# GRU with an int8 FFN on one core: the order of two groups of products on TensorE in even time steps

## The chip, the cores and the metric

One core of a Trainium2 chip runs the whole kernel. The metric is the device time of one execution in microseconds. Three runs of the kernel before took 710.51 to 711.59 us, median 711.34.

## The reference

A GRU runs over T = 64 time steps with a batch of B = 64 and a width of D = 512, all in float32. Each new state then goes through a linear layer with per-token int8 quantization, and the result is added to the input:

```python
def cell(h, x):
    gi = x @ W_ih + b_ih
    gh = h @ W_hh + b_hh
    i_r, i_z, i_n = jnp.split(gi, 3, axis=-1)
    h_r, h_z, h_n = jnp.split(gh, 3, axis=-1)
    r = jax.nn.sigmoid(i_r + h_r)
    z = jax.nn.sigmoid(i_z + h_z)
    n = jnp.tanh(i_n + r * h_n)
    h_new = (1.0 - z) * n + z * h
    return (h_new, h_new)
...
q, in_scale = per_token_quant_int8(hs)
acc = jnp.einsum('bsk,nk->bsn', q, weight, preferred_element_type=jnp.int32)
out = acc.astype(jnp.float32) * in_scale * w_scale[:, 0] + bias
x = x + out.astype(jnp.float16)
```

## The kernel before, in words

Each time step depends on the state of the one before. TensorE has three kinds of product to do, and they are laid out in a written order within each step.

**Recurrence.** h_products (L511) multiplies the transposed state hT with W_hh in float32. The batch has 64 rows, so the 128 columns of the array are used as two halves of 64 (tiles of 128x64): the two halves of the gate columns run side by side. A step has 16 records into ps_rz (L518) and 16 into ps_n (L523).

**gi.** x @ W_ih does not depend on the state. It is computed for two time steps at once (a "pair", 128 tokens), one pair or two ahead. Each float32 operand is split into a high and a low part of type fp32r, and three products (hi x hi, lo x hi, hi x lo) are added up for each of K = 4 chunks of the contraction: 12 products for each of the three column groups i (ps_gi_rz0, ps_gi_rz1, ps_gi_n), 36 for a pair. gi_matmuls(p, ps, i, k_range) (L487, products at L497) issues three products for each k. The chunks are spread over the two steps of a pair to fill TensorE while the other engines work on the gates.

**FFN.** ffn_products(p) (L534, products at L540) multiplies the quantized states q of pair p, as bfloat16, with the weights: four products of 128x512. It waits for q_ready and for acc_scaled_ready of the pair before, and works two pairs behind the recurrence.

The body of the loop (L587) has four steps, and the whole runs as two trips written out, a hardware loop, and the last trip written out. An even step (t2 == 0) issues on TensorE: the recurrence; gi group 1 of the next pair, last k (three products, which complete gi_done[1]); FFN of pair - 2; gi group 2, first three k (nine products); then it waits for h (h_ready, L610), transposes the new state (transpose_h, L505), and issues the last three products of group 2, while ScalarE copies the transposed state to SBUF (L282) for the next recurrence. An odd step issues: the recurrence; a transpose of the inverse scales (L532); 18 products of the pair after next; the wait for h; the transposes; three more products.

VectorE, for each step: copies of finished gi groups into SBUF (take_gi, L338: group 0 in even steps, groups 1 and 2 in odd ones), quantization (L391 to L400, even steps) or scaling of the FFN result (L408, odd steps), then the gates: rz_pre (L436), the row maximum, hn_b (L441), r_hn (L445), n_pre (L448), omz_n (L457), h (L460). ScalarE does the sigmoid (L298), the tanh (L300) and two copies; GpSimd z*h and 1 - z (L259), the low part of x, and the last steps of the output. SyncE issues the loads and stores.

Of the kernel before, what the change touches and what calls it, by code (L numbers as in the profile page):

```python
# [6 lines left out]
def gru_int8_kernel(nc, x_cols, x, cond, W_ih, W_hh, b_ih, b_hh, weight_t, w_scale, ffn_bias, out):  # L7
# [22 lines left out]
    with ctx:  # L30
# [92 lines left out]
        def wait(eng, semaphore, count):  # L123

            if not (isinstance(count, int) and count <= 0):
                eng.wait_ge(semaphore, count)
# [4 lines left out]
        def is_last(trip):  # L131

            return isinstance(trip, int) and trip == TRIPS - 1

        def is_pair(p):

            return not isinstance(p, int) or 0 <= p < PAIRS
# [346 lines left out]
        def _(pe):  # L484
            PARTS = ((x_hi, wih_hi), (x_lo, wih_hi), (x_hi, wih_lo))

            def gi_matmuls(p, ps, i, k_range):  # L487

                if not is_pair(p):
                    return  # L490
                if k_range[0] == 0:
                    wait(pe, gi_used[i], p)
                    pe.wait_ge(x_lo_ready, p + 1)
                cols = slice(i * RZ, (i + 1) * RZ)
                for k in k_range:
                    for part, (xs, ws) in enumerate(PARTS):
                        last = pe.matmul(ps_gi[i][:], xs[:, ps, k], ws[:, k, cols],  # L497
                                         start=(k == 0 and part == 0), stop=(k == K - 1 and part == 2))
                if k_range[-1] == K - 1:
                    last.then_inc(gi_done[i], 1)  # L500

            def transpose_h(t_next, buf):

                for j in range(2):
                    last = pe.transpose(ps_hT[:, j * P:(j + 1) * P], h[:, buf, j * P:(j + 1) * P], ident[:])  # L505
                last.then_inc(hT_done, 1)
# [4 lines left out]
            def h_products(slot, first):  # L511


                for i, (j, kh, k) in enumerate(chunks):
                    if first:
                        pe.wait_ge(whh_loaded[k], 16)
                    for half in range(2):
                        last = pe.matmul(ps_rz[half * B:(half + 1) * B, :], hT[:, slot, 2 * j + kh],  # L518
                                         whh[:, k, half * RZ:(half + 1) * RZ], start=(i == 0), stop=(i == K - 1))
                last.then_inc(rz_done, 1)  # L520
                for i, (j, kh, k) in enumerate(chunks):
                    for half in range(2):
                        last = pe.matmul(ps_n[half * B:(half + 1) * B, 0:HALF], hT[:, slot, 2 * j + kh],  # L523
                                         whh[:, k, N0 + half * HALF:N0 + (half + 1) * HALF],
                                         start=(i == 0), stop=(i == K - 1))
                last.then_inc(n_done, 1)

            def transpose_inv(p, nth, cols):

                if is_pair(p):  # L530
                    pe.wait_ge(inv_wide_ready, nth + 1)
                    pe.transpose(cols[:, 0:P], inv_wide[:], ident[:]).then_inc(inv_cols_done, 1)  # L532

            def ffn_products(p):  # L534

                if is_pair(p):
                    pe.wait_ge(q_ready, p + 1)
                    wait(pe, acc_scaled_ready, p)
                    for i, (j, kh, k) in enumerate(chunks):
                        last = pe.matmul(ps_ffn[:], q[:, 2 * j + kh], ffn_w[:, k], start=(i == 0), stop=(i == K - 1))  # L540
                    last.then_inc(ffn_done, 1)
# [45 lines left out]
            def body(trip):  # L587
                for s in range(BODY):
                    t = BODY * trip + s
                    pair, ps, t2 = 2 * trip + s // 2, s // 2, s % 2  # L590
                    pe.wait_ge(hT_ready, t + 1)
                    if isinstance(t, int) and t == 0:
                        pe.wait_ge(biases_ready, 1)
                    h_products(s, isinstance(t, int) and t == 0)

                    if t2 == 0:
                        gi_matmuls(pair + 1, 1 - ps, 1, range(K - 1, K))
                        ffn_products(pair - 2)
                        gi_matmuls(pair + 1, 1 - ps, 2, range(K - 1))
                        if is_last(trip) and s == BODY - 2:  # L600
                            transpose_inv(LAST - 1, LAST - 1, ps_tok)
                    else:
                        if is_last(trip) and s == BODY - 1:
                            ffn_products(LAST - 1)
                            transpose_inv(LAST, LAST, ps_tok)
                        else:
                            transpose_inv(pair - 1, pair - 1, ps_tok)
                        gi_matmuls(pair + 2, ps, 0, range(K))
                        gi_matmuls(pair + 2, ps, 1, range(K - 2))
                    pe.wait_ge(h_ready, t + 1)  # L610
                    transpose_h(t + 1, (s + 1) % 2)

                    if t2 == 0:
                        gi_matmuls(pair + 1, 1 - ps, 2, range(K - 1, K))
                    else:
                        gi_matmuls(pair + 2, ps, 1, range(K - 2, K - 1))
            steps(pe, body)
            transpose_inv(LAST, LAST + 1, ps_gi[0])
            pe.wait_ge(q_ready, LAST + 2)
# [38 lines left out]
```

## Time and profile before

| | before |
|---|---|
| median of three runs | 711.34 us |
| lowest, highest | 710.51, 711.59 us |
| the profiled execution's own time | 709.47 us |
| its span | 707.6 us |
| mean granted TensorE clock | 0.981 |
| busy, share of the span: PE, DVE, POOL, ACT | 97%, 73%, 28%, 17% |

The span runs from the first to the last instruction of one profiled execution. PE is TensorE's products, PEld its weight loads, DVE VectorE, ACT ScalarE, POOL GpSimd, SP SyncE. A granted clock of 1.00 is 2.4 GHz, the lower level is half of it. The ends of products are modelled, so their starts are the firmer reading. A pair of time steps takes about 21 us.

### The profile page before, as it was taken

How to read it: one execution, taken by the hardware profiler on the slowest of the kernel's cores; microseconds unless marked ns; L12 is line 12 of the kernel's file. 1: busy time of each engine (PE TensorE's matmuls, PEld its weight loads, DVE VectorE, ACT ScalarE, POOL GpSimd, SP SyncE). 2: the span in 40 equal slices, each digit the busy share in tenths (PEclk: the TensorE clock that was granted, in tenths of full speed). 3: DMA queues.
4: the chain of work that ended last, by engine and by line, in shares of the span. 5: the costliest groups of instructions: out<-in, count | busy, mean ns of one | idle time of the engine just before them, and what ended most of it. 6: DMA issues, size and time to landing. Idle time of an engine off the chain costs nothing.

```text
span 707.6 us, 10336 instructions
## 1 busy us (share of the span) xinstructions
PE 683.9 (97%) x3521; PEld 380.3 (54%) x3521; DVE 517.9 (73%) x1083; ACT 119.1 (17%) x239; POOL 199.3 (28%) x228
## 2 busy tenths in 40 slices
PE   8999999999999999999999999999999999999782
PEld 5655555555555555555555555555555555555431
DVE  5656877777787777787777777777778777778746
ACT  5211111111111111111111111111111111111110
POOL 1021332223232233233132333223323313233303
PEclk8999999999999999999999999999999999999977
DMA  8410101111101111100111110111110011111012
GB/s 312 171 31 0 30 17 46 45 45 44 44 8 36 44 44 44 44 21 24 44 44 44 44 41 7 41 44 44 44 44 16 28 44 44 44 44 30 0 31 59
DMA packets 18305, 32.56 MB, mean 46 GB/s; under 512 B 2930, under 2 KB 3826, under 8 KB 18292
## 3 DMA queue, kind: packets, MB, share of 16 engines
q1 hardware_dynamic: 18292, 32.40, 15.8%
q8 instruction: 7, 0.11, 0.1%
q14 instruction: 6, 0.05, 0.0%
HBM read 24.00 MB, written 8.39 MB: 46 GB/s over the span
## 4 chain that ended last, share of the span: by engine, by line
PE 87%; DVE 9%; ACT 1%; issue 1%; DMA 1%; SPq 0%; DVEq 0%; ACTq 0%
PE ps_rz L518 33%; PE ps_gi_rz L497 18%; PE ps_n L523 16%; PE ps_gi_n L497 12%; PE ps_ffn L540 4%; PE ps_hT L505 3%; DVE n_pre L448 3%; DVE omz_n L457 2%; DVE r_hn L445 1%; DVE h L460 1%; PE ps_gi_rz L548 1%; DVE hn_b L441 1%; ACT n_gate L300 1%; PE ps_tok L532 1%; DMA bias_rows<-b_hh 1%
## 5 line engine op out<-in xcount | busy, mean ns | idle before, releaser
L518 PE MATMUL ps_rz<-whh,hT 128*64 128x512 f32 x1024 | 237.0, 605 | 1.0 <-ACT hT L282 1.0
L259 POOL TENSOR_TENSOR zh<-rz,h 128x256 f32<-128x256 f32 x64 | 46.9, 733 | 360.1 <-ACT rz L298 360.1
L518 PEld LDWEIGHTS ps_rz<-whh,hT 128*64 128x64 f32 x1024 | 68.6, 138 | 136.4 <-issue 112.5
L436 DVE TENSOR_TENSOR rz_pre<-ps_rz,gi 128x512 f32<-128x512 f32 x64 | 44.3, 692 | 106.1 <-PE ps_rz L518 106.1
L523 PE MATMUL ps_n<-whh,hT 128*64 128x256 f32 x1024 | 121.4, 379 | 0.0
L523 PEld LDWEIGHTS ps_n<-whh,hT 128*64 128x64 f32 x1024 | 73.4, 137 | 64.4 <-issue 36.6
L497 PE MATMUL ps_gi_rz<-wih_hi,x_hi 128*128 128x512 f32 x248 | 105.4, 425 | 0.4 <-DVE gi L338 0.4
L497 PE MATMUL ps_gi_rz<-wih_hi,x_lo 128*128 128x512 f32 x248 | 97.1, 392 | 0.0
L497 PE MATMUL ps_gi_rz<-wih_lo,x_hi 128*128 128x512 f32 x248 | 97.1, 391 | 0.0
L338 DVE TENSOR_TENSOR gi<-ps_gi_rz,bias_rzn 64x512 f32<-64x512 f32 x128 | 88.1, 688 | 6.2 <-PE ps_gi_rz L548 4.0
L298 ACT ACTIVATE rz<-rz_pre 128x512 f32<-128x512 f32 x64 | 40.4, 631 | 289.3 <-DVE rz_pre L436 289.3
L244 POOL TENSOR_TENSOR x_lo<-x_raw,x_hi 128x512 fp32r<-128x512 f32 x32 | 40.8, 1276 | 132.9 <-ACT x_hi L277 132.9
L338 DVE TENSOR_TENSOR gi<-ps_gi_n,bias_rzn 64x256 f32<-64x256 f32 x128 | 54.0, 422 | 15.6 <-PE ps_gi_n L497 14.3
L497 PEld LDWEIGHTS ps_gi_rz<-wih_hi,x_hi 128*128 128x128 f32 x248 | 48.3, 195 | 19.2 <-issue 12.3
L497 PE MATMUL ps_gi_n<-wih_hi,x_hi 128*128 128x512 f32 x124 | 56.8, 458 | 0.0
L448 DVE TENSOR_TENSOR n_pre<-r_hn,gi 128x256 f32<-128x256 f32 x64 | 54.5, 852 | 2.2
L457 DVE TENSOR_TENSOR omz_n<-omz,n_gate 128x256 f32<-128x256 f32 x64 | 40.1, 627 | 18.3 <-ACT n_gate L300 15.5
L497 PEld LDWEIGHTS ps_gi_rz<-wih_lo,x_hi 128*128 128x128 f32 x248 | 46.5, 188 | 10.2
L300 ACT ACTIVATE n_gate<-n_pre 128x256 f32<-128x256 f32 x64 | 26.8, 418 | 144.9 <-DVE n_pre L448 144.9
L497 PEld LDWEIGHTS ps_gi_rz<-wih_hi,x_lo 128*128 128x128 f32 x248 | 46.8, 189 | 6.3
L497 PE MATMUL ps_gi_n<-wih_hi,x_lo 128*128 128x512 f32 x124 | 48.7, 393 | 0.0
L497 PE MATMUL ps_gi_n<-wih_lo,x_hi 128*128 128x512 f32 x124 | 48.6, 392 | 0.0
(74 smaller groups left out, 626.2 us busy)
## 6 DMA issues: line engine op xcount, KB each, us to landing
x_raw<-x_cols SPq DMA_DIRECT2D x32, 256.0 KB, 2.7
x_tok<-x SPq DMA_DIRECT2D x64, 128.0 KB, 2.7
out<-y_tok SPq DMA_DIRECT2D x62, 128.0 KB, 2.3
wih<-W_ih SPq DMA_DIRECT2D x12, 256.0 KB, 5.1
whh<-W_hh SPq DMA_DIRECT2D x4, 768.0 KB, 9.1
ffn_w<-weight_t SPq DMA_DIRECT2D x1, 256.0 KB, 11.6
wscale_row<-w_scale SPq DMA_DIRECT2D x1, 256.0 KB, 11.6
fbias_row<-ffn_bias SPq DMA_DIRECT2D x1, 256.0 KB, 12.2
```

The source lines that it names most:

```text
L244: pool.tensor_tensor(x_lo[:, s], x_raw[:, s], x_hi[:, s].bitcast(F32), ALU.subtract).then_inc(x_lo_ready, 1)
L259: pool.tensor_tensor(zh[:], rz[:, HALF:RZ], h[:, s % 2], ALU.mult).then_inc(zh_ready, 1)
L298: act.activation(rz[:], rz_pre[:], ACT.Sigmoid).then_inc(rz_ready, 1)
L300: act.activation(n_gate[:], n_pre[:], ACT.Tanh).then_inc(n_ready, 1)
L338: last = dve.tensor_tensor(gi[rows, ps, t2, cols], src, bias_rzn[rows, cols], ALU.add)
L436: dve.tensor_tensor(rz_pre[:], ps_rz[:], gi[:, ps, t2, 0:RZ], ALU.add).then_inc(rz_pre_ready, 1)
L448: dve.tensor_tensor(n_pre[:], r_hn[:], gi[:, ps, t2, RZ:], ALU.add).then_inc(n_pre_ready, 1)
L457: dve.tensor_tensor(omz_n[:], omz[:], n_gate[:], ALU.mult).then_inc(omz_n_ready, 1)
L497: last = pe.matmul(ps_gi[i][:], xs[:, ps, k], ws[:, k, cols], start=(k == 0 and part == 0), stop=(k == K - 1 and part == 2))
L518: last = pe.matmul(ps_rz[half * B:(half + 1) * B, :], hT[:, slot, 2 * j + kh], whh[:, k, half * RZ:(half + 1) * RZ], start=(i == 0), stop= ...
L523: last = pe.matmul(ps_n[half * B:(half + 1) * B, 0:HALF], hT[:, slot, 2 * j + kh], whh[:, k, N0 + half * HALF:N0 + (half + 1) * HALF], sta ...
L540: last = pe.matmul(ps_ffn[:], q[:, 2 * j + kh], ffn_w[:, k], start=(i == 0), stop=(i == K - 1))
```

## The change

In even steps the FFN products are issued straight behind the recurrence, and the three gi products behind them.

```diff
                     if t2 == 0:
+                        ffn_products(pair - 2)
                         gi_matmuls(pair + 1, 1 - ps, 1, range(K - 1, K))
-                        ffn_products(pair - 2)
                         gi_matmuls(pair + 1, 1 - ps, 2, range(K - 1))
```

## Rows read from the trace of the kernel before

**Rows 1.** The page, part 1: busy time and share of the span

```profile
PE 683.9 (97%) x3521; PEld 380.3 (54%) x3521; DVE 517.9 (73%) x1083; ACT 119.1 (17%) x239; POOL 199.3 (28%) x228
```

**Rows 2.** The chain of waits, 357 to 368 us: start, us, what

```profile
358.81 3.58 PE ps_rz L518 x16
362.39 1.73 PE ps_n L523 x16
364.12 0.91 PE ps_gi_rz L497 x3
365.02 0.88 PE ps_ffn L540 x4
365.90 2.07 PE ps_gi_n L497 x9
```

**Rows 3.** The timeline: start, us, engine, line, instruction; h and its transposes

```profile
357.19 0.42 DVE L460 TENSOR_TENSOR h<-omz_n,zh 128x256 f32<-128x256 f32 x1
...
357.67 0.20 PEld L505 LDWEIGHTS ps_hT<-ident,h 128*128 128x128 f32 x2 [0.46 <-DVE h L460]
...
366.52 0.42 DVE L460 TENSOR_TENSOR h<-omz_n,zh 128x256 f32<-128x256 f32 x1
...
367.81 0.38 PE L505 MATMUL ps_hT<-ident,h 128*128 128x128 f32 x2
```

**Rows 4.** The timeline of PE, 363.7 to 366.7 us (an even step)

```profile
363.73 0.39 PE L523 MATMUL ps_n<-whh,hT 128*64 128x256 f32 x2
...
364.39 0.40 PE L497 MATMUL ps_gi_rz<-wih_hi,x_lo 128*128 128x512 f32 x1
364.63 0.40 PE L497 MATMUL ps_gi_rz<-wih_lo,x_hi 128*128 128x512 f32 x1
...
365.09 0.59 PE L540 MATMUL ps_ffn<-ffn_w,q 128*128 128x512 bf16 x2
...
365.52 0.38 PE L540 MATMUL ps_ffn<-ffn_w,q 128*128 128x512 bf16 x1
365.97 0.40 PE L497 MATMUL ps_gi_n<-wih_hi,x_lo 128*128 128x512 f32 x1
...
366.67 0.39 PE L497 MATMUL ps_gi_n<-wih_hi,x_lo 128*128 128x512 f32 x1
```

**Rows 5.** The timeline of PE and PEld, last even and last odd step

```profile
679.89 0.38 PE L523 MATMUL ps_n<-whh,hT 128*64 128x256 f32 x2
...
680.43 0.59 PE L540 MATMUL ps_ffn<-ffn_w,q 128*128 128x512 bf16 x2
...
690.54 0.38 PE L523 MATMUL ps_n<-whh,hT 128*64 128x256 f32 x2
...
691.08 0.10 PEld L540 LDWEIGHTS ps_ffn<-ffn_w,q 128*128 128x128 bf16 x1
```

**Rows 6.** Who waited for whom, PEld: us in total, times, longest

```profile
PEld ps_gi_rz L497 <- issue: 12.3, 32, 0.4
...
PEld ps_ffn L540 <- issue: 8.9, 31, 0.4
```

**Rows 7.** Weight loads of ps_ffn and ps_gi_n: ns min/median/max

```profile
L540 PEld LDWEIGHTS ps_ffn<-ffn_w,q x124: 95/98/101, 71.7 to 691.3; 128*128 128x128 bf16 x124
...
L497 PEld LDWEIGHTS ps_gi_n<-wih_hi,x_hi x124: 187/188/190, 31.6 to 661.4; 128*128 128x128 f32 x124
```

**Rows 8.** The timeline of DVE: q, the copy of gi, rz_pre

```profile
360.25 0.43 DVE L400 TENSOR_SCALAR q<-rounded 128x512 bf16<-128x512 f32 x1
...
366.98 1.39 DVE L338 TENSOR_TENSOR gi<-ps_gi_rz,bias_rzn 64x512 f32<-64x512 f32 x2
...
351.60 0.69 DVE L436 TENSOR_TENSOR rz_pre<-ps_rz,gi 128x512 f32<-128x512 f32 x1 [1.08 <-PE ps_rz L518]
```

**Rows 9.** Windows, 689 to 692 us: busy (x) by engine, PEclk, DMA, GB/s

```profile
689.00:692.00 3.00, 2.89 (x22) 1.29 (x18) 2.33 (x7) 0.63 (x1) 1.25 (x2) 1.00 0.00 0
```

**Rows 10.** The chain of waits at the end of the kernel

```profile
673.08 5.46 PE ps_rz L518 x16
```

## The prediction

> **What bounds the kernel now.** I read the views from coarse to fine. The page's busy times have TensorE at 97% of the span [rows 1], so even the order of its work can cost time. Next I read the chain of waits over an even step in the steady part [rows 2]. In the even step nothing but TensorE stands on it: recurrence (ps_rz, ps_n), three ps_gi_rz products, four FFN products, nine ps_gi_n products, then the transposes of h. The number to see is that three ps_gi_rz products take 0.91 us there, while nine ps_gi_n take 2.07, or 0.23 each. Three at 0.23 would be 0.69, so about 0.22 us is lost where the recurrence hands over to gi. Four FFN products take 0.88, 0.22 each, and the nine behind them show no loss.
>
> Whether time taken from TensorE reaches the end depends on the transposes of h, so I read when h is written and when they start [rows 3]. In the even step h is finished at 366.52 + 0.42 = 366.94 and the transposes start at 367.81: TensorE is 0.87 us late and h waits for it. In the odd step h is finished at 357.19 + 0.42 = 357.61, and the weight load of the transposes starts at 357.67 after 0.46 us of idle time charged to h: there the gate chain on VectorE and ScalarE ends last. The change touches even steps only, which is the kind where TensorE is last.
>
> **What the change moves.** One call moves past one other. No instruction, DMA or semaphore is added or removed, and no queue but TensorE's changes its order. It matters only in even steps that have both parts. ffn_products(pair - 2) needs pair 2 or more, gi_matmuls(pair + 1) needs pair 30 or less. That leaves 29 of the 64 steps.
>
> **The main term, piece by piece.** I compare the stretch from the start of the last pair of recurrence products to the start of the second ps_gi_n product. I take the second product behind each hand-over, because the start of a first one is modelled: it is shown as 0.50 or 0.58 us long, and the delay shows in the next start.
> Before: 365.97 - 363.73 = 2.24 us [rows 4].
> After, four pieces:
> (a) Last recurrence pair to second FFN product. The steady steps do not have this, but two steps at the end (pair 31, and the last step of all) already run FFN right behind the recurrence: 680.43 - 679.89 = 0.54, and again 691.08 - 690.54 = 0.54, where the weight load marks the start [rows 5]. The same hand-over to gi takes 364.39 - 363.73 = 0.66.
> (b) Second to fourth FFN product: 365.52 - 365.09 = 0.43 [rows 4].
> (c) Fourth FFN product to second gi product: 365.97 - 365.52 = 0.45 [rows 4], two products' worth, so this hand-over is free. I take it for ps_gi_rz too: same operand types, shapes and weight load.
> (d) Three more gi products: 366.67 - 365.97 = 0.70 [rows 4]. The hand-over from ps_gi_rz to ps_gi_n inside it now meets the two semaphore waits that stood behind FFN; both were satisfied there at no visible cost.
> Sum 0.54 + 0.43 + 0.45 + 0.70 = 2.12. The saving is 2.24 - 2.12 = 0.12 us a step, about 0.02 either way since each reading is rounded to 0.01. Times 29 this is **3.5 us**.
>
> That it repeats I read from the idle times of the weight loads [rows 6]: ps_gi_rz idles 12.3 us over 32 times, 0.38 each, and ps_ffn 8.9 us over 31, or 29 at 0.28 and two at 0.39. So the first FFN load still waits 0.39 behind the recurrence; what differs is the load after that wait. It takes 98 ns for an FFN tile and 188 ns for a gi tile [rows 7], a difference of 0.09 us, and behind an FFN or gi product the 188 ns lie beside a product of 0.22 us. The change therefore puts the short load in the place where a load can't be hidden. By that explanation alone the saving would be 0.09 x 29 = 2.6 us; the two hand-overs measured as wholes say 0.12, which I take, and 0.09 stays as an inner bound.
> The Trainium skill ("TensorE: Matmul & The Clock Gate", Weight-path perf modes) says that the fast weight load is used for 128 weights of a type other than FP32. By that rule the 98 ns against 188 ns are lasting properties of the two types, which the trace agrees with.
>
> **Waits that the move could create.** FFN now starts about 0.9 us earlier in the step, three gi products ahead of its old place. It waits for q, finished at 360.25 + 0.43 = 360.68, over 3 us before the recurrence ends at about 364.1 [rows 2, 8]: free. It also waits for acc_scaled of the pair before, written in the odd step before that: free. The other side is the three ps_gi_rz products, now about 0.88 - 0.12 = 0.76 us later. They complete gi_done[1], for which VectorE's copy waits at the head of the next odd step. It starts at 366.98 [rows 8], after h. The last of the three would end near 364.63 + 0.40 + 0.76 = 365.8 [rows 4], so about 1.2 us is left: free. If that cover were gone, every microsecond beyond it would delay rz_pre of the odd step, behind 1.1 us of VectorE's idle time there (it sits idle for 1.08 us before rz_pre at 351.60) [rows 8]. FFN's result is used only after the copies in that step, so its earlier end triggers nothing.
>
> The even step's 0.87 us of lateness shrinks to 0.75, so h is not yet last. The odd step is measured from its own recurrence: its wait for h neither grows nor shrinks.
>
> **The sum.** The profiled execution took 709.47 us, with a span of 707.6. 709.47 - 3.5 = 706.0. The median of the runs is 711.34, which is 1.87 above that execution, so I carry the same 1.87 over: **707.9 us**.
>
> **Rivals.**
> First, a hand-over from the recurrence has one price whatever comes next, and the 0.12 belongs to the ends, where TensorE has just idled. It would give 711.3. For it: both FFN rows are from the end, where TensorE has waited and the recurrence at 673.08 runs slower than usual [rows 10]. Against it: around the second of them the granted clock was 1.00, the upper level of 2.4 GHz [rows 9], and 188 against 98 ns is a visible reason.
> The Trainium skill ("TensorEngine Tiling (Array Packing)", Key Properties) says that changing the tiling mode drains TensorE, and the recurrence's tiles are 128x64 where gi and FFN have 128x128. By that rule alone either order pays the same and this rival's 711.3 would come out; the trace agrees as far as the idle time ahead of the load goes, 0.38 and 0.39 us [rows 6], and has the load itself on top.
>
> Second, slower: the hand-over from FFN to ps_gi_rz is not free as the one to ps_gi_n is, since it resumes an accumulation begun a step earlier. The most a hand-over costs in these rows is the 0.22 us behind the recurrence. Then each step gains 0.12 and loses 0.22, net 0.10 x 29 = 2.9 us: 714.2. It decides from a cost of 0.12 per hand-over. Against it: nine ps_gi_n products behind FFN lose nothing, and the operand types are the same.
>
> Third, the gain is made and partly given back: some work that runs by its own clock (a DMA, GpSimd beside VectorE) lands worse in the odd step, whose chain is last by only some tenths of a microsecond. Half lost: 711.34 - 1.7 = 709.6.
>
> Fourth, the tail. The recurrence at 673.08 takes 5.46 us where 3.58 is usual [rows 2, 10], because the granted clock was at its lower level (1.2 GHz) for part of it after TensorE had waited for h. An earlier arrival at that point can shift how much runs at the lower level, by up to about 1.9 us in either direction; nothing in the trace says which, so it goes into the range and not into the sum.
>
> That the change doesn't do what it says can't well be: two calls with separate tiles are exchanged, in the order in which the code issues them.
>
> **How the numbers follow.** About 0.2% (1.4 us) is what a measurement can tell from no change. Forecast 0.72; one price for all 0.11; FFN to ps_gi_rz costs extra 0.04; partly given back 0.13. Faster: the forecast, nearly all of it, and most of the third case, 0.82. Same: most of the first rival and the rest of the third, 0.13. Slower: the second rival and a bad tail on top of no gain, 0.05. Range: the low end is 707.9 less 1.4 for the tail and the rounding of 0.02 x 29, so 706.5. The high end is half the gain, 709.6, plus 0.7 of tail and scatter, so 710.3. It leaves out the rivals without a gain.
>
> **What would show it.** In the chain of the changed kernel an even step should read: four FFN products about 0.99 us, three ps_gi_rz about 0.69, nine ps_gi_n 2.07. The sum of the three is 3.86 before [rows 2] and should be near 3.75. The idle time ahead of ps_ffn's weight load should be 0.39 us 31 times (12 us in all), and that ahead of ps_gi_rz should shrink to the few steps without FFN. The wait for h in odd steps should be as before, and VectorE should have no new wait for ps_gi_rz. The forecast is wrong if ps_gi_rz behind FFN takes over 0.75, if FFN takes over 1.05, or if these are right and odd steps grow.

## The result, and the profile after

| | before | after |
|---|---|---|
| median in the first comparison | 710.51 us (7 executions, 708.02 to 711.59) | 704.54 us (7 executions, 704.00 to 708.45) |
| ratio, 95% interval | | 0.9935 [0.9909, 0.9961] |
| the profiled execution's own time | 709.47 us | 708.45 us |
| its span | 707.6 us | 706.6 us |
| second comparison, further executions | 707.45 us (35 executions, 704.94 to 711.95) | 704.59 us (12 executions, 701.28 to 708.78) |
| ratio, 95% interval | | 0.996 [0.9933, 0.9987] |

The change makes the kernel faster, by between 0.1% and 0.9% if both intervals are taken together. The forecast was 3.5 us, which on 707.45 us is a ratio of 0.9951; both intervals hold it. The forecast time did not come out: 704.54 us lies under the low end of 706.5. Of the same change, the medians of the first comparison show 6.0 us, those of the second 2.9, and the two profiled executions 1.0. What the change itself does and what an execution happens to do have to be kept apart here.

The chain of waits after, over the same steps as [rows 2] (start, us, what):

```profile
358.17 0.44 PE ps_hT L505 x2
358.61 0.70 PE ps_gi_rz L497 x3
359.31 3.58 PE ps_rz L518 x16
362.89 1.73 PE ps_n L523 x16
364.62 0.16 issue
364.78 0.81 PE ps_ffn L540 x3
365.59 0.69 PE ps_gi_rz L497 x3
```

The three ps_gi_rz products now take 0.69 us instead of 0.91. FFN has 0.97 us (0.16 and 0.81) instead of 0.88. It is listed x3 because the record of its first product is missing, here and in 29 other steps; TensorE's busy time in the page of after is too low for that reason, and is no measure of the gain. (The second profile of the kernel before, before_again, lacks as many. In two_to_odd below no record is missing, and there FFN behind the recurrence is listed x4 with the same 0.97 us.) The nine ps_gi_n products before the transposes took 2.08 in the even step one pair earlier, against 2.07 before. The three groups come to 3.74 us where they took 3.86; the forecast said near 3.75.

The timeline of TensorE in that step, answering to [rows 4]:

```profile
364.23 0.39 PE L523 MATMUL ps_n<-whh,hT 128*64 128x256 f32 x2
364.78 0.59 PE L540 MATMUL ps_ffn<-ffn_w,q 128*128 128x512 bf16 x2 [0.16 <-issue]
...
365.21 0.38 PE L540 MATMUL ps_ffn<-ffn_w,q 128*128 128x512 bf16 x1
365.65 0.39 PE L497 MATMUL ps_gi_rz<-wih_hi,x_lo 128*128 128x512 f32 x1
...
366.35 0.39 PE L497 MATMUL ps_gi_n<-wih_hi,x_lo 128*128 128x512 f32 x1
```

From the last recurrence pair to the second ps_gi_n product it is 366.35 - 364.23 = 2.12 us, against 2.24 before. With the first record missing, the first one shown is the second FFN product: 364.78 - 364.23 = 0.55. The fourth FFN product to the second gi product is 365.65 - 365.21 = 0.44, so that hand-over is free for ps_gi_rz too. State h is finished at 367.03 + 0.42 = 367.45 and its transposes start at 368.19: TensorE is still 0.74 us late in the even step (forecast 0.75).

The idle time ahead of weight loads, answering to [rows 6], and the odd step's wait for h:

```profile
PEld ps_hT L505 <- DVE h L460: 20.8, 33, 4.1
PEld ps_ffn L540 <- issue: 11.9, 31, 0.4
```

FFN's load now stands behind the recurrence all 31 times, 0.38 us each, and ps_gi_rz is gone from this list but for steps without FFN. The wait for h was 20.9 us over 33 times before and is 20.8 now: nothing was given back there.

Now the whole execution. I split each profiled span at two recurrences: the first (A is its start), and that of the second last time step (B is the distance of 62 steps between them, the steady part); C is the rest of the span, good to 0.1 us. All are starts of the first ps_rz product in the timeline, and a step's length below is the distance from its first ps_rz product to that of the next step. The kernels of the later rows are described with the experiments.

| kernel | A: start | B: 62 steps | C: rest | span | us of that execution |
|---|---|---|---|---|---|
| before | 25.75 | 647.33 | 34.5 | 707.6 | 709.47 |
| before_again | 26.48 | 647.18 | 32.6 | 706.3 | 708.18 |
| after | 27.92 | 643.82 | 34.9 | 706.6 | 708.45 |
| after_again | 27.85 | 643.72 | 34.9 | 706.5 | 708.32 |
| ffn_later | 24.41 | 647.23 | 34.6 | 706.2 | 708.03 |
| f32r_old_order | 24.01 | 647.85 | 32.7 | 704.6 | 706.42 |
| f32r_new_order | 23.87 | 647.33 | 34.2 | 705.4 | 707.24 |
| tail_fill | 28.42 | 643.62 | 31.4 | 703.4 | 705.21 |
| one_to_odd | 23.74 | 637.81 | 35.5 | 697.1 | 698.86 |
| one_to_odd_fill | 24.11 | 637.46 | 31.3 | 692.9 | 694.76 |
| two_to_odd | 28.15 | 636.61 | 34.7 | 699.5 | 701.28 |
| warm_4 | 26.81 | 637.88 | 31.3 | 696.0 | 697.84 |
| warm_16 | 23.34 | 637.62 | 31.3 | 692.3 | 694.10 |

B repeats to 0.2 us for the loops of before and after (0.4 us for that of the four kernels with one product moved), and the change takes 647.33 - 643.82 = 3.51 us from it (3.46 in the second pair). The profiled execution of after lost 2.17 us of that in A, before the changed code had run, and 0.4 in C. Nothing in A differs between the two programs.

### The profile page after: what moved, and what is told of

It is laid out like the page before. It is cut to its first block, busy times and chain, and to the rows that moved or that the text cites. A ratio compares the mean times of both kernels' runs of the same rounds, so it can differ in the third digit from the quotient of the medians.

```text
span 706.6 us, 10306 instructions
## 1 busy us (share of the span) xinstructions
PE 679.3 (96%) x3491; PEld 383.1 (54%) x3521; DVE 517.9 (73%) x1083; ACT 119.0 (17%) x239; POOL 200.9 (28%) x228
## 4 chain that ended last, share of the span: by engine, by line
PE 87%; DVE 9%; issue 2%; ACT 1%; DVEq 0%; ACTq 0%
PE ps_rz L518 33%; PE ps_gi_rz L497 17%; PE ps_n L523 16%; PE ps_gi_n L497 12%; PE ps_ffn L540 3%; PE ps_hT L505 3%; DVE n_pre L448 3%; DVE omz_n L457 2%; DVE r_hn L445 1%; DVE h L460 1%; PE ps_gi_rz L548 1%; DVE hn_b L441 1%; ACT n_gate L300 1%; PE ps_ffn L555 1%; PE ps_tok L532 1%
## 5 line engine op out<-in xcount | busy, mean ns | idle before, releaser
L497 PE MATMUL ps_gi_rz<-wih_hi,x_hi 128*128 128x512 f32 x248 | 107.7, 434 | 0.4 <-DVE gi L338 0.4
L244 POOL TENSOR_TENSOR x_lo<-x_raw,x_hi 128x512 fp32r<-128x512 f32 x32 | 42.5, 1330 | 129.4 <-ACT x_hi L277 129.4
L497 PE MATMUL ps_gi_n<-wih_hi,x_hi 128*128 128x512 f32 x124 | 51.5, 415 | 0.0
```

What stands on the lines that cost most here:

```text
L244: pool.tensor_tensor(x_lo[:, s], x_raw[:, s], x_hi[:, s].bitcast(F32), ALU.subtract).then_inc(x_lo_ready, 1)
```

## The experiments

**after_again and before_again**: the two kernels, unchanged, in more executions.

> The changed kernel again, in more rounds. Theory A (only the even steps changed): the profile again has even steps 9.96 us apart instead of 10.08, a saving of 29 x 0.12 = 3.5 us between the first and the last recurrence, and whatever the total shows beyond 3.5 us comes from the start (before the first recurrence, 25.75 us in the profile of before and 27.92 in that of after) and changes its sign or size from run to run; ratio near 0.995. Theory B (the move brings a further gain that no step shows, in the start or the tail): ratio at or under 0.9925 (5.3 us) again, with a start or tail shorter than before in most executions.

> The kernel before against itself, to see the scatter. Theory A: the executions spread over 3 us or more (they did so over 708.0 to 711.6), in groups, and the median of a few can lie 1 to 2 us off; ratio 1.000 with an interval of 0.2 to 0.3% either way. Theory B: ratio 1.000 and a spread well under 1 us, which would leave no room for a chance part in the 6 us between the medians.

after_again came to 0.996 [0.9933, 0.9987], and its even steps are 9.96 us apart, as in after, where those of before are 10.08. before_again came to 1.001 [0.9984, 1.0036], with executions from 705.33 to 711.82, and the 35 executions of before that ran beside these spread over 7.0 us. Theory A holds: the start and the rest of after_again (27.85 and 34.9) are both longer than those of before_again (26.48 and 32.6), so no gain hides there in the profiled executions, one of each kernel. The spread is over twice the 3 us that were named as the least, and it is what the three executions shown ahead of the prediction (710.51 to 711.59) did not show. Only 7 of the 35 later ones lie above 710 us.

**f32r_old_order and f32r_new_order**: q and the FFN weights held in another type, with either order.

```diff
-        ffn_w = sb("ffn_w", [P, K, D], BF16)
+        ffn_w = sb("ffn_w", [P, K, D], F32R)
-        q = sb("q", [P, K, P], BF16)
+        q = sb("q", [P, K, P], F32R)
```

> The order of before, but q and the FFN weights are held in fp32r instead of bfloat16, so an FFN weight load takes 188 ns like a gi load instead of 98. In this order no FFN load stands behind the recurrence (outside of the last two steps). Load theory: hand-overs as before, only the four products 0.227 instead of 0.216 us each: even steps about 10.12 us instead of 10.08, 1.3 us slower than before (ratio 1.002). One-price theory: the same.

> The new order with q and the FFN weights in fp32r. Load theory: the hand-over from the recurrence to FFN takes 0.66 us to the second product, like that to gi, instead of 0.54, so the new order gains nothing over the old: even steps about 10.12 us, as in the kernel with fp32r and the old order, ratio to before 1.002. One-price theory (it is the place of the FFN products or the number of changes of kind, not the load, that saves 0.12): even steps about 10.00 us, 2.2 us faster than before (ratio 0.997).

The ratios are 1.0012 [0.9983, 1.0041] and 1.0025 [1.0002, 1.0048]; the spread of executions hides a difference of this size, and the steps decide. The weight load of f32r_new_order (ns min/median/max), the idle time ahead of it, and the chain:

```profile
L540 PEld LDWEIGHTS ps_ffn<-ffn_w,q x124: 186/188/190, 69.0 to 689.1; 128*128 128x128 f32 x124
PEld ps_ffn L540 <- issue: 11.9, 31, 0.4
```

```profile
362.41 1.13 PE ps_ffn L540 x4
363.54 0.68 PE ps_gi_rz L497 x3
364.22 2.04 PE ps_gi_n L497 x9
```

The chain of f32r_old_order:

```profile
362.77 0.90 PE ps_gi_rz L497 x3
363.68 0.93 PE ps_ffn L540 x4
364.60 2.05 PE ps_gi_n L497 x9
```

With 188 ns loads the hand-over cost goes from gi to FFN almost in full: from the old order to the new gi gets 0.22 us shorter and FFN 0.20 longer. The sums of the three groups are 3.85 in the new order and 3.88 in the old. Even steps are 10.09 us in the new order and 10.11 in the old, and B shrinks by 0.52 us, 0.02 a step, where the bfloat16 kernel gains 0.12. So about 0.10 of the 0.12 hangs on the operand type of the product that stands behind the recurrence. What changes with the type in the trace is the length of the load (98 against 188 ns), while the idle time ahead of it stays at 11.9 us over 31 times, as in after. The edit changes the whole type, though, so that it is the load and nothing else of the type is argued from this. The other 0.02 is there in fp32r, where the loads are alike. A step has one change of kind of product fewer in the new order, which may be the reason; no run tests it. The one-price theory, which asked for 10.00 us here, falls. I expected 10.12 in both orders, and did not expect the 0.02 between them.

**ffn_later**: the FFN products moved the other way, behind the first three ps_gi_n products.

```diff
                         gi_matmuls(pair + 1, 1 - ps, 1, range(K - 1, K))
+                        gi_matmuls(pair + 1, 1 - ps, 2, range(1))
                         ffn_products(pair - 2)
-                        gi_matmuls(pair + 1, 1 - ps, 2, range(K - 1))
+                        gi_matmuls(pair + 1, 1 - ps, 2, range(1, K - 1))
```

> From the kernel before, the FFN products are moved later instead of earlier: behind three of the nine ps_gi_n products. The hand-over behind the recurrence stays one to gi. If the gain of the change comes from what stands right behind the recurrence, this gains nothing: even steps 10.08 us as before, ratio 1.000. If any exchange of the FFN products' place helps (for instance because the first ps_gi_n products then run beside less work of other engines), even steps come under 10.05.

0.9999 [0.9976, 1.0022], even steps 10.08 us, B 647.23. The three ps_gi_rz products behind the recurrence take 0.91 us, as in before. So moving FFN does not help by itself; together with the fp32r pair this says that what counts is what stands right behind the recurrence.

**tail_fill**: products of the zeroed warm tile where TensorE would wait in the last three steps.

```diff
+            def fill(n):
+                pe.wait_ge(gi_used[0], PAIRS)
+                for _ in range(n):
+                    pe.matmul(ps_gi[0][:], warm[:, 0:P], warm[:], start=True, stop=True)
...
                         if is_last(trip) and s == BODY - 2:
+                            fill(4)
                             transpose_inv(LAST - 1, LAST - 1, ps_tok)
...
                             ffn_products(LAST - 1)
+                            fill(7)
                             transpose_inv(LAST, LAST, ps_tok)
...
+                    if is_last(trip) and s > 0:
+                        fill({1: 17, 2: 2, 3: 5}[s])
                     pe.wait_ge(h_ready, t + 1)
```

> The changed kernel, with products of the zeroed warm tile put where TensorE would wait in the last three steps (their results are not used): 17 while h of the third last step is awaited, 4 and 2 in the second last, 7 and 5 in the last. Theory: the two recurrences of the tail that took 5.5 and 5.0 us in the profile after, for 3.5 usual, did so because the clock was lowered after TensorE had waited; with it kept busy both take about 3.6 us, which saves up to 3.4 us against the changed kernel in executions like the profiled one and 1 to 3 us in the median, and leaves only the start to scatter. Ratio to before 0.991 to 0.994. Rival: the clock does not depend on these gaps, or the added products delay h's transposes by as much: ratio like that of the changed kernel alone, 0.995.

0.9905 [0.987, 0.994], median 701.94 us. The windows of the tail in after, and then in tail_fill (busy by engine with counts, granted clock, DMA share, GB/s):

```profile
666.00:671.00 5.00, 1.04 (x7) 0.43 (x3) 4.13 (x8) 0.45 (x2) 3.98 (x4) 0.81 0.00 0
671.00:677.00 6.00, 5.53 (x18) 1.66 (x18) 1.04 (x3) 0.38 (x1) 0.00 (x0) 0.59 0.35 90
```

```profile
666.00:671.00 5.00, 4.79 (x27) 2.04 (x24) 4.06 (x8) 1.01 (x2) 3.98 (x4) 1.00 0.00 0
671.00:677.00 6.00, 5.39 (x32) 2.41 (x34) 2.78 (x9) 0.91 (x2) 0.00 (x0) 1.00 0.35 90
```

The chain of after and that of tail_fill at the two last recurrences:

```profile
671.74 5.69 PE ps_rz L518 x16
...
683.03 5.17 PE ps_rz L518 x16
```

```profile
672.05 3.65 PE ps_rz L518 x16
...
681.28 3.68 PE ps_rz L518 x16
```

TensorE had worked 1.04 of 5 us before the clock was at 0.59 on average; with the gap filled the clock stays at 1.00, its upper level of 2.4 GHz. The two recurrences get 2.04 and 1.49 us shorter, and C goes from 34.9 to 31.4. This is shown by the edit: only the filling differs. A is 28.42 here, which is why the execution still took 705.21 us, the longest of the six.

**one_to_odd and two_to_odd**: one, or two, of the three ps_gi_rz products of the even step moved into the odd step before it, on top of the change.

```diff
-            def gi_matmuls(p, ps, i, k_range):
+            def gi_matmuls(p, ps, i, k_range, parts=range(3)):
...
-                    for part, (xs, ws) in enumerate(PARTS):
+                    for part in parts:
+                        xs, ws = PARTS[part]
...
-                if k_range[-1] == K - 1:
+                if k_range[-1] == K - 1 and 2 in parts:
...
             gi_matmuls(1, 1, 1, range(K - 1))
+            gi_matmuls(1, 1, 1, range(K - 1, K), range(1))
...
-                        gi_matmuls(pair + 1, 1 - ps, 1, range(K - 1, K))
+                        gi_matmuls(pair + 1, 1 - ps, 1, range(K - 1, K), range(1, 3))
...
                         gi_matmuls(pair + 2, ps, 1, range(K - 2))
+                        gi_matmuls(pair + 2, ps, 1, range(K - 1, K), range(1))
```

(two_to_odd has range(2) for range(1), and range(2, 3) for range(1, 3).)

> The changed kernel, with one of the three ps_gi_rz products of the even step moved ahead into the odd step before it, where TensorE waits 0.2 to 0.3 us for h. Theory (even steps are bound by TensorE, odd ones by the chain to h): even steps 9.96 - 0.23 = 9.73 us, odd steps 10.84 and 10.93 as before or up to 0.04 longer, so another 30 x 0.2 = 6 us: ratio to before 0.986 to 0.988. Rival: both kinds of step are bound by TensorE as a whole, or the odd step's chain is pushed back by the product: odd steps longer by 0.2, ratio 0.995 like the change alone.

> As one_to_odd, but two of the three ps_gi_rz products are moved into the odd step before. Theory: one product has filled the 0.2 to 0.3 us for which the odd step's TensorE waited for h, so the second only shifts time: even steps 9.74 - 0.23 = 9.51 us, odd steps 10.84 and 10.93 plus 0.2 or a little less, ratio to before 0.984 to 0.986 as with one. Rival (odd steps have more room than the idle time shows): odd steps unchanged, 7 us faster than with one product, ratio 0.975.

one_to_odd: 0.9845 [0.9812, 0.9878]. two_to_odd: 0.9846 [0.9819, 0.9873]. The odd step in the chain of one_to_odd, and of two_to_odd:

```profile
347.28 4.32 PE ps_gi_rz L498 x19
351.61 0.25 PE ps_hT L506 x2
351.86 0.70 PE ps_gi_rz L498 x3
```

```profile
351.26 4.58 PE ps_gi_rz L498 x20
355.85 0.22 PE ps_hT L506 x2
356.06 0.70 PE ps_gi_rz L498 x3
```

In after the same stretch is 4.09, 0.03 of issue, and 0.44 for the transposes, of which about 0.2 is due to waiting for h (where h is there in time, they take 0.22). With one product more it is 4.32 and 0.25, a sum of 4.57 against 4.56. The odd steps stay at 10.84 and 10.92 us and the even ones fall from 9.96 to 9.74. With two more, nothing is left of the wait in the step shown, the odd steps grow to 11.05 to 11.07, the even ones fall to about 9.50, and B gains only another 1.2 us. That shows what each kind of step is bound by: even steps by TensorE, odd steps by the chain to h with 0.2 to 0.3 us to spare on TensorE.

**one_to_odd_fill**: the moved product and the filled tail together.

> Both together, the moved product and the filled tail. If the two are independent, the gains add: ratio to before 0.983 to 0.986 (some 10 to 12 us).

0.9838 [0.9803, 0.9874], median 696.29 us against 697.67 for one_to_odd. In the parts the gains add (B 637.46, C 31.3). In the medians of six executions each the tail's share does not stand clear of the spread.

**warm_4 and warm_16**: one_to_odd_fill with WARM = 4 or 16 instead of 10.

> As one_to_odd_fill, with 4 warm-up products ahead of the bias products instead of 10. Theory (the executions differ at the start because the clock rises early in some and late in others): the bias products wait for their load in any case, so nothing is saved by fewer; the clock rises later, the first recurrence starts at 26 us or later in most executions, and the median is 1 to 3 us above that of one_to_odd_fill (696.3). Rival (the start is set by the loads, not by the clock): same median, same spread.

> As one_to_odd_fill, with 16 warm-up products instead of 10. Theory: at the lower clock they end near 7.6 us instead of 5.2, up to 2 us after the bias vectors have landed, but the clock is up earlier and in more of the executions, so the spread over executions (4 us with 10) shrinks to 2 us or so at about the same median, 695 to 698. Rival (the start is set by the loads): the median is 2 us higher and the spread the same.

warm_4: 0.9849 [0.9824, 0.9875], median 697.8 us (696.77 to 698.07). warm_16: 0.9818 [0.979, 0.9846], median 694.69 us (694.10 to 697.13), the lowest of all versions. warm_4 starts late as expected (A is 26.81), and its median is 1.5 us above that of one_to_odd_fill, but the intervals overlap. Both sets of executions spread less (1.3 and 3.0 us) than those with 10 (4.0), so a narrower spread is not special to 16, and with 16 it did not shrink to the 2 us expected. The medians of warm_4 and warm_16 differ by 3.1 us, but with five executions each the intervals still overlap. The chain at the start, first in before, then in after, then in warm_16 (ps_gi_rz of the first pair; the ps_rz line of warm_16 is the bias products):

```profile
5.73 1.93 PE ps_rz L561 x8
...
12.44 1.28 PE ps_gi_rz L548 x3
...
15.56 0.69 PE ps_gi_rz L548 x3
```

```profile
15.95 1.28 PE ps_gi_rz L548 x3
17.23 0.46 PE ps_gi_n L548 x2
17.69 0.69 PE ps_gi_rz L548 x3
```

```profile
6.35 1.86 PE ps_rz L562 x8
...
9.08 1.36 PE ps_gi_rz L549 x5
10.44 0.47 PE ps_gi_n L549 x2
10.90 0.69 PE ps_gi_rz L549 x3
```

Three products of 128x512 take 1.28 us at the lower level of the clock (1.2 GHz) and 0.69 at the upper. In after they are at the lower level until about 17 us. In before the eight bias products at 5.73 run at the upper level (0.24 each), and the products from about 8 to 15 us at the lower. In warm_16 all products shown are at the upper level, from 6.35 us on. A is 27.92, 25.75 and 23.34 us in this order: the longer the first products run at the lower level, the later the first recurrence. A load has a part in it too:

```profile
2.05 3.54 DMA bias_rows<-b_hh
```

```profile
2.05 4.17 DMA bias_rows<-b_hh
```

The chain of before (first) and that of before_again (second) go through this load of a bias vector, and it took 0.63 us longer in the second, whose A is 0.73 later. The chain of after up to A has no load in it. So the clock sets most of the differences in A and the bias load some tenths of a microsecond; that 16 warm-up products make the rise early reliably rests on one profile and five times.

## Why the prediction was right, and where it was wrong

**The saving in the steady part: right.** 29 steps, 0.12 us each, 3.5 us; measured 3.51 and 3.46 in B. The four pieces came out as 0.55, 0.43, 0.44 and 0.70, sum 2.12. The explanation by the load fits in size: 0.10 of the 0.12 goes with the operand type (I had 0.09 for the load), and 0.02 with the order.

**The waits that the move could create: none, as argued.** VectorE's copy of ps_gi_rz still starts straight behind h (367.49, with h finished at 367.45), and the odd steps' wait for h is 20.8 us against 20.9. The even step was never near the point where h is last.

**The rivals.** One price for all falls with B, which shows the gain in the steady steps and not only at the end, and the fp32r pair says where most of it comes from. An extra price for the hand-over from FFN to ps_gi_rz is not there: two products' worth took 0.44. Partly given back: B shows no loss. The tail does move by chance (C is 32.6 to 35.5 where the tail is not filled), by the mechanism named.

**The sum: wrong, at one step.** "The median of the runs is 711.34, which is 1.87 above that execution, so I carry the same 1.87 over." This took three executions within 1.1 us for the kernel's level. They were all from the upper end of a spread of 7 us: over 35 others the median is 707.45, and 707.45 - 3.5 = 704.0, where 704.54 and 704.59 were measured. Against that median the base in 707.9 is some 3.9 us too high, while the term for the change came out. The seven executions of the kernel before in the first comparison, three of them the same three, still had a median of 710.51; that 6.0 us lie between it and 704.54 is chance on top of the 3.5, and the second comparison did not repeat it. The range failed for the same reason. It had 1.4 us below for the tail and the rounding together, though its own terms were 1.9 (the tail) and 0.6 (0.02 x 29), and nothing for the start, though the trace of before has first-pair products at two speeds. A differs by 4.0 us (24.41 in ffn_later to 28.42 in tail_fill) between profiled executions of programs that are the same up to there.

The view cited against the first rival, a granted clock of 1.00 near the last step [rows 9], was sound there (the FFN products are at their usual pitch), but the same column is not sound at the start, as the last section says.

## What to carry to other kernels

When TensorE goes from one kind of product to another and does not load ahead, as behind the recurrence here (0.38 us idle ahead of the load), the first weight load lies open; put the product with the shortest load there (98 ns here instead of 188), and read the price from the second product behind the hand-over. Then look which steps TensorE bounds and which a chain bounds, and move single products from the first into the idle time of the second: here that took 6.0 us from B, more than the reordering. And keep the base out of the forecast: predict a difference, and where times of the same kernel spread by more than the difference, compare the part of the trace that the change touches.

## What the runs showed of the hardware that I had not expected

The page's granted clock reads 1.00 where products ran at the lower level. Windows of after (PE and the other engines' busy time with counts, granted clock, DMA share, GB/s):

```profile
5.50:9.00 3.50, 3.50 (x9) 0.99 (x10) 2.04 (x3) 2.56 (x5) 0.11 (x1) 1.00 1.03 385
9.00:15.00 6.00, 6.00 (x20) 3.94 (x17) 4.68 (x9) 4.78 (x8) 0.00 (x0) 1.00 1.06 386
```

Yet the products between 11 and 17 us are 0.43 us apart, where 0.23 is usual. The same windows of before:

```profile
5.50:9.00 3.50, 3.27 (x16) 1.40 (x16) 2.58 (x4) 2.61 (x5) 0.09 (x1) 0.82 0.99 342
9.00:15.00 6.00, 6.00 (x17) 4.67 (x16) 5.81 (x11) 4.50 (x8) 0.00 (x0) 0.54 1.05 378
```

Here the column does show the lower level, in products that come at the same pitch, three in 1.28 us. The clock of before fell within the first of these windows, in which TensorE was busy for 3.27 of 3.5 us. So at the start of an execution the pitch of the products has to be read, not the column.

A kernel without any data-dependent path differs by 7 us in 707 from one execution to the next. In the profiled executions the steady part repeats to 0.2 to 0.4 us, and the differences lie in the start and the tail, most of them with the clock. That the clock makes the whole spread of the executions without a profile is not shown: their mean granted clock does not order them (0.983 at 709.41 us, 0.985 at 711.84), and it is blind at the start, as above. The Trainium skill ("TensorE: Matmul & The Clock Gate", What's actually happening) says that the ramp at the start varies between executions and is under 1% of a typical span. The traces agree (A differs by 4.0 us between the same starts, 0.6%), but here that is larger than the whole effect of the change.
